# Attention loop of a graph network: transposes of the next sources placed behind the sums by source, the copy of them ahead of ScalarE's second group, VectorE's source rows behind its softmax chain

## Time and profile before

| what | value |
|---|---|
| time, median of 3 (lowest to highest) | 5285.81 us (5280.31 to 5288.29) |
| profiled execution: its own time, span | 5279.3 us, 5277.5 us |
| busy in the span: PE, DVE, ACT, POOL | 64%, 45%, 26%, 43% |
| window 4600 to 4900 us: PE, DVE, ACT, POOL busy | 210.96, 193.67, 187.62, 155.78 us |
| the same window: mean granted TensorE clock | 0.72 |
| VectorE's source rows of one group (L2778, 4 operations) | 0.87 us |
| VectorE's block columns (L2784) | 0.97 us |
| ScalarE's L936 and L937, distances of one group | 0.71 us each |
| ScalarE's L941 and L942, one-hot rows of one group | 0.61 us each |
| ScalarE's L1190, copy of the turned sources | 0.58 us |

### The profile page before, as it was taken

One profiled execution on the slowest core, in us unless ns is written; L12 is line 12 of the kernel. 1 busy time (PEld: TensorE's weight loads), 2 busy tenths in 40 slices (PEclk: granted clock), 3 DMA queues, 4 the chain that ended last, 5 costly groups with the idle time before them and its releaser, 6 DMA issues.

```text
span 5277.5 us, 65519 instructions
## 1 busy us (share of the span) xinstructions
PE 3362.0 (64%) x18673; PEld 2183.2 (41%) x18674; DVE 2396.5 (45%) x6319; ACT 1369.8 (26%) x3030; POOL 2245.8 (43%) x2362
## 2 busy tenths in 40 slices
PE   3599998997833343433333366666686577777776
PEld 2254454444422222322223333434344455555555
DVE  5866665445512222222212222323247566666666
ACT  2655551000400000000000000000003566666665
POOL 3000000000166666666656666666621555555553
PEclk7699999998956666666655577777797676777777
DMA  2211113221712222222221122322230222222222
GB/s 77 59 76 76 50 62 138 98 97 49 209 45 69 70 64 70 68 65 69 70 58 46 44 82 80 90 84 82 79 89 24 47 50 50 50 50 51 50 50 60
DMA packets 265798, 368.94 MB, mean 70 GB/s; under 512 B 64035, under 2 KB 194634, under 8 KB 260666
## 3 DMA queue, kind: packets, MB, share of 16 engines
q1 hardware_dynamic: 187830, 248.24, 14.4%
q0 software_dynamic: 74464, 114.31, 9.0%
q10 hardware_dynamic: 3364, 4.69, 0.3%
HBM read 261.10 MB, written 105.93 MB: 70 GB/s over the span
## 4 chain that ended last, share of the span: by engine, by line
PE 31%; issue 21%; POOL 17%; another core or an unknown queue 13%; DVE 13%; DMA 2%; DVEq 2%; ACT 1%; POOLq 0%; SPq 0%; ACTq 0%
POOL GS L771 17%; PE psum L1473 14%; PE psum L1385 4%; PE psum L1404 3%; PE psum L1342 3%; DMA GS<-xw_table,stage 2%; DVE O L2792 1%; PE psum L1542 1%; DVE HT L2772 1%; PE psum L1593 1%; PE psum L1594 1%; PE psum L1675 1%; DVE GS L2082 1%; DVE HA L2778 1%
## 5 line engine op out<-in xcount | busy, mean ns | idle before, releaser
L771 POOL DMA_INDIRECT GS<-xw_table,stage x1664 | 1577.1, 948 | 1569.5 <-issue 1204.0
L1404 PE MATMUL psum<-GS 128*128 128x96 f32 x3328 | 606.3, 341 | 606.8 <-DMA GS<-xw_table,stage 441.9
L1473 PE MATMUL psum<-HA,HT 128*128 128x512 fp8e4 (+1 forms) x3822 | 853.4, 370 | 22.9 <-DVE HT L2275 22.9
L771 POOL DMA_INDIRECT HA<-p_table,stage x624 | 600.2, 962 | 579.1 <-ACT stage L1167 353.9
L1404 PEld LDWEIGHTS psum<-GS 128*128 128x128 f32 x3328 | 563.2, 253 | 660.1 <-issue 648.9
L2096 DVE TENSOR_TENSOR HA<-HA,psum 128x96 f32 x208 | 53.0, 255 | 1576.5 <-remote 994.8
L2082 DVE TENSOR_SCALAR GS<-iota,HT,wt 128x96 f32<-128x96 f32 x1680 | 449.5, 351 | 228.0 <-issue 226.8
L1473 PEld LDWEIGHTS psum<-HA,HT 128*128 128x128 bf16 x3822 | 359.2, 98 | 355.6 <-DVE HT L2275 23.6
L1363 PE MATMUL psum<-Wcat,codes 128*128 128x512 f32 x196 | 178.1, 1063 | 463.3 <-DVE codes L2610 429.4
L1122 ACT ACTIVATE HA<-psum 128x392 fp8e4<-128x392 f32 x784 | 349.7, 495 | 261.8 <-PE psum L1342 238.9
L873 ACT ACTIVATE stage<-edge_cols 128x16 int32<-128x16 int32 (+1 forms) x104 | 22.1, 215 | 1326.7 <-remote 669.0
(11 more groups left out here) (428 smaller groups left out, 4655.7 us busy)
## 6 DMA issues: line engine op xcount, KB each, us to landing
HT<-dst_rows SPq DMA_DIRECT2D x212, 256.0 KB
xw_table<-HT SPq DMA_DIRECT2D x100, 512.0 KB, 3.2
adj<-HA SPq DMA_DIRECT2D x13, 3136.0 KB, 9.6
GS<-xw_table,stage POOLq DMA_INDIRECT x1664
Wcat<-adj SPq DMA_DIRECT2D x45, 512.0 KB
HA<-adj SPq DMA_DIRECT2D x13, 1600.0 KB
HA<-adj SPq DMA_DIRECT2D x13, 1536.0 KB
HA<-adj SPq DMA_DIRECT2D x20, 512.0 KB
```

The source lines that it names most:

```text
L771: nc.gpsimd.indirect_dma_start(out=to, out_offset=None, in_=table, in_offset=bass.IndirectOffsetOnAxis(ap=idx, axis=0)).then_inc(done, 16)
L1404: last = nc.tensor.matmul(bank[h][:, 0:WINDOW], G3[g][:, j, :], S_pair[h][:, t, :], start=(t == 0), stop=(t == 2 * GT - 1))
L1473: last = nc.tensor.matmul(bank[s][:, 0:w], Hs4[:, b, t, :], tile[:, b * GW:b * GW + w], start=(b == 0 and t == 0), stop=(b == SRCS - 1 and ...
```

```diff
--- before.py
+++ after.py
@@ -1166,7 +1166,7 @@
                 act.wait_ge(logits_done, it + 1)
                 nc.scalar.activation(stage16[u][:, :], p_row_i[:, bass.ds(it * L16, L16)], ACT.Copy).then_inc(idx16, 1)
 
-            def rows_ahead(it, u, g):
+            def rows_ahead(it, u, g, beside=None):
 
                 lo = lo_l3[u][:, g * GT:(g + 1) * GT, :]
 
@@ -1177,6 +1177,8 @@
                         last = nc.scalar.activation(lo[:, j, :], iota[:, 0:P], ACT.Abs,
                                                     bias=neg_lo[:, bass.ds(it * L16 + g * GT + j, 1)])
                     last.then_inc(lo_abs, 1)
+                    if beside:
+                        beside()
 
                 one_hot_rows(it, g, [oht_l3[:, g, h, :] for h in range(2)], q_looked, it * 4 + g + 1,
                              source_distances if g < 2 else None)
@@ -1246,14 +1248,19 @@
             with act.Fori(0, ITERS // 2) as i2:
                 for u in range(2):
                     it = i2 * 2 + u
-                    for g in range(2):
-                        rows_ahead(it + 1, 1 - u, g)
-                    act.wait_ge(soft_in, it + 2)
-                    nc.scalar.activation(y5, z5, ACT.Exp).then_inc(soft_exp, 1)
-                    stage_16(it + 2, u)
+
+                    def exponential():
+
+                        act.wait_ge(soft_in, it + 2)
+                        nc.scalar.activation(y5, z5, ACT.Exp).then_inc(soft_exp, 1)
+                        stage_16(it + 2, u)
+
+                    rows_ahead(it + 1, 1 - u, 0)
                     copy_sources(it + 1)
+                    rows_ahead(it + 1, 1 - u, 1, exponential)
                     for g in range(2, 4):
                         rows_ahead(it + 1, 1 - u, g)
+            act.sem_inc(lo_ready, 1)
 
             with if_rest(act):
                 with act.Fori(0, GROUPS) as k:
@@ -1713,6 +1720,8 @@
                 lookup(g)
             pe.wait_ge(q_split, 2)
             look_up_sources(0)
+            pe.wait_ge(p_taken, 1)
+            turn_sources(1, 1)
             with pe.Fori(0, ITERS // 4) as i4:
                 for turn in range(4):
                     it = i4 * 4 + turn
@@ -1720,8 +1729,6 @@
                     first = first_blocks(it * 4 + 4, 1)
                     pe.wait_ge(logits_done, it + 2)
                     look_up_logits(it + 1, 1 - u, first)(0)
-                    pe.wait_ge(p_taken, it + 1)
-                    turn_sources(it + 1, 1 - u)
                     at = first_blocks(it * 4, 4) if turn == 0 else ahead
                     ahead = first + first_blocks(it * 4 + 5, 3)
                     lookup = look_up_logits(it + 1, 1 - u, ahead)
@@ -1736,6 +1743,8 @@
                         for j in range(GT):
                             last = by_source(u, g * GT + j)
                         last.then_inc(scattered, 1)
+                    pe.wait_ge(p_taken, it + 2)
+                    turn_sources(it + 2, u)
                     pe.wait_ge(parts5, it + 2)
                     for g in range(4):
                         for j in range(GT):
@@ -2793,17 +2802,22 @@
                                         hi_l3[:, at, :].unsqueeze(3).broadcast_to([P, GT, 49, A5]),
                                         b5[:, at, :].unsqueeze(2).broadcast_to([P, GT, 49, A5]), ALU.mult).then_inc(ready5, 1)
 
+                    def rows_and_blocks(g):
+
+                        if g >= 2:
+                            source_rows(g)
+                        by_block_and_anchor(g)
+
                     dve.wait_ge(gathered[u], 64 * 2 * ITERS + 16 * (L16 - LOOKED) * (i2 + 1))
                     dve.wait_ge(q_looked, it * 4 + 4 + 4)
-                    then(V.reduce_sum(z5, bank[4 + u][:, 0:L16 * B5].rearrange("p (j t a) -> p j a t", t=PARTS, a=A5), AX.X),
-                         lambda: source_rows(2))
+                    then(V.reduce_sum(z5, bank[4 + u][:, 0:L16 * B5].rearrange("p (j t a) -> p j a t", t=PARTS, a=A5), AX.X))
                     V.tensor_tensor(z5, z5, p_rows[u][:, :, 0:A5], ALU.add).then_inc(logits_done, 1)
-                    source_rows(3)
                     dve.wait_ge(logits_done, it + 3)
 
-                    then(V.scalar_tensor_tensor(z5, z5, 0.01, z5, ALU.mult, ALU.max), block_columns)
+                    then(V.scalar_tensor_tensor(z5, z5, 0.01, z5, ALU.mult, ALU.max))
                     then(V.reduce_max(m5, z5, AX.X))
                     V.tensor_tensor(z5, z5, over(m5, L16, A5), ALU.subtract).then_inc(soft_in, 1)
+                    block_columns()
                     source_blocks(it + 1)
                     for g in range(3):
                         columns(g)
@@ -2819,7 +2833,7 @@
                         if g is None:
                             ins.then_inc(parts5, 1)
                         else:
-                            then(ins, lambda: by_block_and_anchor(g))
+                            then(ins, lambda: rows_and_blocks(g))
 
                     split(b5, d5, b5p, interleaved)
                     take_sources(it + 1, 1 - u)
```

## The result

The changed kernel takes 5448.14 us (median of 8 runs, 5441.98 to 5458.33) beside 5281.48 us before in the same runs (5275.01 to 5288.29): ratio 1.0316, 95% interval 1.0305 to 1.0328, slower by 167 us. The prediction said slower, but 5328 us, and its range ended at 5365 us. Its profiled execution has a span of 5451.4 us.

A forecast was written before the change was run, and what follows sets the result against it. Bound by VectorE's 8.2 us chain, then TensorE's 13.7 us of sums. Sums starting 9.0 to 9.1 us behind the release instead of 8.26 add 0.8 us per iteration, about 42 us in 52: 5328 us, range 5238 to 5365.

The forecast's parts named there:

- the 13.7 us between the start of the sums by source and VectorE's next release: Attention loop: taken as TensorE's sums, 13.7 us of the 21.94 us iteration, following VectorE's chain of 8.2 us.
- posts of TensorE after 4619.5: TensorE's semaphore updates late in an iteration: seem to reach other engines only with VectorE's release at 4627.24.
- ScalarE's later group 1: ScalarE's distances and one-hot rows of group 1, after waiting for the transposes: ready 5.7 us behind the release.
- a copy 1.0 us behind the release: ScalarE's copy after the transposes: starts about 1.0 us behind VectorE's release and takes 0.58 us.
- The terms given for group 1: ScalarE after the copy's start: copy 0.58, distances 1.3, source distances 1.28, exponential and indices 0.5, one-hot rows 1.15 us.
- four transposes: TensorE, behind its sums: 1.09 us, or 0.9 at full clock, which ScalarE first waits for.
- The staging of the indices: ScalarE, between group 1's source distances and one-hot rows: 0.5 us together with the exponential.
- VectorE's shorter chain: VectorE ahead of the first product: two times 0.87 us of source rows leave; 0.97 us of block columns only move.
- The 0.9 us an iteration: VectorE's estimated saving per iteration, after steps that hid the moved block columns show their gaps.
- ScalarE's new wait for the transposes: ScalarE waits for transposes behind TensorE's sums before group 1, where it had made both distances before the release.
- the 0.8 us an iteration: Net loss through TensorE's second lookup, 0.5 us, and source lookups, 2.7 us, with VectorE's saving lost; about 42 us in 52.
- The other side named: Transposes finish right behind the last recorded sum, ScalarE's work fits its idle 5.85 us: 5239 us; chance of faster 0.30.

## Why the prediction was wrong

**The main cause.** The change made ScalarE stage the indices of GpSimd's 12 gathers 7.39 us (mean) behind VectorE's release, its first step of an iteration, where it was 4.00 us before, because the exponential and the indices now stand behind the copy of the turned sources, which waits for transposes behind TensorE's sums. The gathers start 0.81 us behind the indices, and VectorE's next release comes 17.1 to 17.3 us behind the first of them, in both kernels. VectorE does not wait there for these gathers, which are for the iteration after; it waits for TensorE's last lookup, which by the record had ended 7.5 us earlier in the kernel before (4619.73, release 4627.23). While the gathers were in flight most semaphore updates of TensorE (its posts) came late, and those still outstanding came together some 1.2 us behind the last packet of the gathers. So a later start of the gathers makes the iteration longer: 3.39 us in the 49 iterations or so that are limited in this way make 166 us, and 167 us were measured (5448.14 beside 5281.48 us). Moving the indices alone, in the kernel before, from 4.00 to 6.87 us made it 123.5 us slower (5404.67 beside 5281.17 us). Taking ScalarE's order back, and leaving the rest of the change, made the kernel 0.56% faster than before (5283.28 beside 5312.73 us on one chip).

**What bounds the loop: wrong, and the step that failed.** The prediction read the 13.7 us between the start of the sums by source and VectorE's next release as TensorE's own time, kept it fixed, and let GpSimd's idle 7 us in each iteration count for nothing: its sum has no term for the start of the gathers. The 13.7 us are no property of the sums: by the recorded times these go by in 9.6 us (4613.55 to 4623.14), and with 6 gathers in place of 12 (the source half of the logits of 6 tiles left out) the iteration fell from 22.0 to 14.9 us with all of TensorE's work in place. What stays the same is the time from the first gather to the release, 17.1 us before and 17.3 after. Two distances in the trace of before show it: 4610.10 to 4627.23 and 4632.05 to 4649.17 are 17.13 and 17.12 us, and the idle GpSimd was waiting for ScalarE, on a path that closes the loop. An engine can be idle for a third of the iteration, as GpSimd is here, and still be a link of the loop's chain.

**The way there: seen, not followed.** The prediction noted that posts of TensorE after 4619.5 reach the others only with the release. It took this as a delay of the transposes alone. The same observation says that something holds up these posts, and it did not name the last packet of the gathers, 1.2 us ahead of them.

**ScalarE's later group 1: right in kind, too small.** The prediction let ScalarE's copy of the turned sources, and with it the one-hot rows of group 1 that TensorE's second lookup needs, come later. Expected was a copy 1.0 us behind the release; it came 3.95 us behind (4627.55 - 4623.60). TensorE had 10 or 11 instructions of sums left at the release, up to 4627.07, ahead of the transposes. With four or five updates outstanding it had gone on one instruction at a time, and this met the sums of group 2 in the changed kernel and only the sums by destination in the kernel before. The sums then started 10.65 us behind the release (4634.25 - 4623.60), expected were 9.0 to 9.1. (The terms given for group 1 add up to 5.8 us and not 5.7; and four transposes, put at 0.9 us at full clock, took 0.60 us in the changed kernel. Neither matters beside the missing 3 us.) The staging of the indices was in the prediction's list of ScalarE's work, with 0.5 us together with the exponential, but what waits for it was not asked.

**VectorE's shorter chain: right up to the exponential.** Its exponential input came 1.51 us behind the release in the changed kernel (4625.11 - 4623.60), before 3.58 us. The 0.9 us an iteration that this was to save can't be seen in the changed kernel: ScalarE's exponential came so much later that the first product was done 9.8 us behind the release (4633.43 - 4623.60), before 8.2 us. With the change kept but ScalarE's order of before, the indices were staged 0.72 us earlier than before and 0.57 us an iteration were won (29.5 us in 52).

**Direction and size.** Slower was forecast, and it came out so. That was in part luck: ScalarE's new wait for the transposes was rightly seen, but the 0.8 us an iteration went through TensorE's lookups and not through the start of the gathers, which counted; the measured 3.2 us an iteration (167 / 52) is four times as much. The other side named, 5239 us with the transposes in time for ScalarE's idle stretch, did not come about: the sums ahead of the transposes were themselves not through by the release, and what TensorE posts in that stretch comes late.

**The posts.** The Trainium skill, "Perfetto Trace Analysis", section "Tensor Engine Instruction (MATMUL, LD_WEIGHTS)", says that the reported end of a matmul is an estimate and that its semaphore update is pushed only after PSUM has acknowledged the writes. This trace agrees as far as it goes: a recorded end of 4617.19 had its update at 4617.20, one of 4619.54 at 4627.12, both behind it. That updates come 8 or 11 us late while gathers are in flight is what the runs here show.

**What stays open.** Why the posts are late is not shown, only when. Which part of a gather in flight holds them up (its descriptors, its small packets or its semaphore increments) was not tried. SyncE's broadcast loads alone, at 98 GB/s, don't, and the gathers do at 3 GB/s. It is not a reload of TensorE's instructions: the trace has no transfer of instructions between 4200 and 5200 us. Nor is it a full hold from the first gather to the last: in the kernel before the post of the sums of group 0 came in time, 7.1 us behind the first gather; in the changed one that of the source lookups came 4.2 us late, also 7.1 us behind the first gather, and the next one only with the release; with the indices staged earlier, three posts came within the burst, some 2.9 us apart. With 6 gathers TensorE's own lookups set the release in some iterations, so that run shows that the 13.7 us were not TensorE's own, but not a fixed time behind the gathers.

## What to carry to other kernels

Find the loop's chain by what keeps its length from iteration to iteration, not by which engine is busy: measure from each repeated start to the next release in two or three iterations, the idle engines included, and follow small staging operations to whom they feed. Before ScalarE's (or any in-order engine's) work is put behind a wait, list everything that now stands behind that wait, and how late each of its readers already starts. Where gathers and TensorE's handovers share a loop, try to let the burst of gathers cover work whose posts nobody needs: here indices at 3.3 to 4.0 us behind the release were best, and both later (6.9 us, +2.4%) and earlier (1.7 us, +3.9%) were worse. An earlier start of a step on the chain is no gain by itself, as it moves what that step delays.

## What the runs showed of the hardware

While GpSimd's indirect gathers (128 rows each, 1.25 us apart) were in flight, TensorE's semaphore updates came up to 11.5 us behind the recorded ends of their matmuls (4637.08, posted 4648.57) and then 0.09 us apart; ScalarE's and VectorE's came in time (ends of 4620.16 and 4615.05, updates at 4620.17 and 4615.06). With four or five outstanding, TensorE's instructions were recorded singly at 0.70 us or multiples of it. Halving the gathers took 381 us off the kernel (4931.35 beside 5312.73 us), though their queue moves only 3 GB/s. Halving the body of TensorE's loop changed nothing (ratio 1.0003), and no instructions were loaded in the loop behind its first passes (none between 4200 and 5200 us).
